# Latent attention's queries from latents by each head's matrix, and a first attention with shorter tiles

**Profile.** How to read it: one execution, slowest core, us unless ns; L and a number is a source line. 1 busy time by engine, 2 the same in 40 slices (tenths; PEclk the granted TensorE clock), 3 DMA queues, 4 the chain that set the end, 5 groups by cost and what they waited for, 6 DMA issues and landing times. The chain is left out here.

```text
span 399.4 us, 9285 instructions; the slowest of 8 cores (392.9 to 399.4 us)
## 1 busy us (share of the span) xinstructions
PE 346.2 (87%) x3548; PEld 273.5 (68%) x3548; DVE 276.0 (69%) x606; ACT 218.7 (55%) x414; POOL 165.2 (41%) x234
## 2 busy tenths in 40 slices
PE   1686996695998999967979998798999999999994
PEld 0334665474885788845878777586767788888884
DVE  4659779749879668847788545968855367665554
ACT  3745566447886679855444964545675465222220
POOL 4426669732532326515754632746953221000000
PEclk9968579779899999989877999999999999999999
DMA  7600000410000000019100001200211010000000
GB/s 165 209 2 1 2 3 0 139 37 1 2 1 0 2 0 2 2 38 302 36 2 2 3 2 25 86 1 4 67 41 37 19 53 1 2 2 26 2 0 29
DMA packets 4606, 13.43 MB, mean 34 GB/s; under 512 B 1289, under 2 KB 1426, under 8 KB 4306
## 3 DMA queue, kind: packets, MB, share of 16 engines
q1 hardware_dynamic: 4562, 12.84, 11.0%
HBM read 12.31 MB, written 0.52 MB: 32 GB/s over the span
## 5 line engine op out<-in xcount | busy, mean ns | idle before, releaser
L1953 ACT ACTIVATE kept_qT<-two_bank 128x512 f32<-128x512 f32 x32 | 19.0, 597 | 45.5 <-PE two_bank L45 45.5
L434 POOL TENSOR_TENSOR kept_x<-one_key_memory,kept_x 128x512 f32<-128x512 f32 x18 | 25.5, 1414 | 28.6 <-ACT one_key_memory L1024 26.4
L1784 DVE TENSOR_TENSOR kept_qT<-two_bank,kept_qT 128x512 f32<-128x512 f32 x32 | 21.8, 690 | 21.8 <-PE two_bank L45 19.8
L827 DVE SCALAR_TENSOR_TENSOR one_key_memory<-one_bank,one_up_b,one_key_memory 128x512 f32<-128x512 f32 x36 | 26.1, 747 | 14.7 <-ACT one_key_memory L1002 11.5
L43 PE MATMUL one_bank<-kept_xnT_high,one_up_high 128*128 128x512 f32 x72 | 30.9, 430 | 5.9 <-DVE one_key_memory L827 5.7
L1603 PEld LDWEIGHTS two_bank<-two_key_memory,kept_qT 128*128 128x128 f32 x256 | 30.6, 192 | 1.4 <-issue 0.3
L1603 PE MATMUL two_bank<-two_key_memory,kept_qT 128*128 128x128 f32 x256 | 31.2, 275 | 0.2 <-DVE kept_x L1797 0.2
L1002 ACT ACTIVATE one_key_memory<-one_bank,one_up_b 128x512 f32<-128x512 f32 x36 | 24.3, 696 | 11.3 <-PE one_bank L45 9.8
L44 PE MATMUL one_bank<-kept_xnT_low,one_up_high 128*128 128x512 f32 x72 | 29.2, 406 | 0.0
L45 PE MATMUL one_bank<-kept_xnT_high,one_up_low 128*128 128x512 f32 x72 | 29.2, 405 | 0.0
L43 PE MATMUL two_bank<-kept_xnT_high,two_up_high 128*128 128x512 f32 x64 | 26.6, 416 | 0.0
(11 more groups left out here) (329 smaller groups left out, 947.4 us busy)
## 6 DMA issues: line engine op xcount, KB each, us to landing
one_up<-in_up SPq DMA_DIRECT2D x3, 768.0 KB, 8.1
two_ao_memory<-in_up SPq DMA_DIRECT2D x4, 512.0 KB, 5.1
two_wout<-in_xout SPq DMA_DIRECT2D x1, 1024.0 KB, 11.7
two_key_memory<-in_down SPq DMA_DIRECT2D x1, 1024.0 KB, 5.9
one_down_memory<-in_down SPq DMA_DIRECT2D x1, 576.0 KB, 6.9
kept_x<-in_x SPq DMA_DIRECT2D x2, 256.0 KB, 6.7
one_r_memory<-in_ctxT SPq DMA_DIRECT2D x1, 512.0 KB, 8.9
two_causal<-in_causal SPq DMA_DIRECT2D x1, 512.0 KB, 3.6
```

The source lines that it names most:

```text
L434: pool.tensor_tensor(rows, weighed[:, n % RING], rows, ALU.add).then_inc(added, 1)
L827: dve.scalar_tensor_tensor(out=prod[:, m % R, hf, :], in0=bank[:, H_BANK + 2 * hf + 1, :], scalar=up_b[:, ei, 2 * hf + 1:2 * hf + 2], in1= ...
L1784: dve.tensor_tensor(hidden[:, m % RING, hf, :], bank[:, H_BANK + 2 * hf + 1, :], first[:, m % RING, hf, :], ALU.mult)\
L1953: act.activation(first[:, m % RING, hf, :], bank[:, H_BANK + 2 * hf, :], ACT.Silu).then_inc(first_ready, 1)
```

**Starting point.**

| | before |
|---|---|
| time, median of 3 runs | 400.72 us (400.34 to 401.05) |
| profiled execution | 401.21 us, span of its slowest core 399.4 us (cores 392.9 to 399.4) |
| busy, share of the span | TensorE 87%, VectorE 69%, ScalarE 55%, GpSimd 41% |
| TensorE busy from 0 to 20 us, 20 to 36, 36 to 68, 68 to 96 | 8.73, 11.12, 27.53, 20.82 us |
| TensorE busy from 124 to 150 us, 150 to 167, 167 to 177.4, 177.4 to 200 | 25.70, 16.57, 6.92, 19.74 us |
| granted clock in these eight stretches | 1.00, 0.79, 0.73, 0.82, 1.00, 1.00, 0.98, 0.86 |
| causal mask's load | issued at 177.38 us, lands 3.6 us later |

**Task.**

```python
# layer 0: 16 heads of 8, on xn = layernorm(x)
Q, K, V = xn @ Wq + bq, xn @ Wk + bk, xn @ Wv + bv
scores = Q K^T / sqrt(8) + 0.3 * log(sigmoid(sines of positions and phases) + 1e-6)
x = x + softmax(scores) V @ Wo + bo
...
# layer 1: 16 heads, latent rank 64, on h = layernorm(x)
latent = einsum('btc,rc->btr', h, basis_w)
core_sym = 0.5 * (core + core.T)
centered = head_residual - head_residual.mean(axis=0, keepdims=True)
head_mats = core_sym[None] / 16 + centered                # 16 x 64 x 64
lt = einsum('btr,hrs->bhts', latent, head_mats)
att = softmax(causal(einsum('bhts,bus->bhtu', lt, latent) / sqrt(64)))
v = h @ v_w.T + v_b
x = x + (att @ v) @ o_w.T + o_b
```

**Modification.** Queries of the latent attention come from the latents: for each pair of heads two products with a 64 x 64 head matrix, in plain 32-bit floats, each in a quarter of TensorE's array, two pairs together in all four quarters. The matrices basis times head, their two parts and the parts of the rows are gone; GpSimd adds the core to all heads in one step. The latents of the first half are made in the first phase, which also does the last expert's output one tick earlier. In the first attention, normalising and transposing behind the cross step come a tick earlier (BODY is 10, not 11), values go to ScalarE alone and into two PSUM banks, the second half's keys to ScalarE, spreading keys is divided anew, and the logarithm and the exponential's table load are put earlier.

```diff
-        BODY, LATER, ADD_LATER = 11, 3, 4
-        LOGITS = (BODY, BODY + 5)
+        BODY, LATER, ADD_LATER = 10, 3, 4
+        LOGITS = (BODY + 1, BODY + 5)
...
-        BY_DVE, BY_ACT, BY_POOL = (range(0, 2), range(2, 3), range(0, 2), range(2, 3)), \
-            (range(3, 4), range(4, 5), range(3, 4), range(4, 5)), (range(5, 6), range(6, HP), range(5, 6), range(6, HP))
+        BY_DVE, BY_ACT, BY_POOL = (range(0, 4), range(0, 1)), (range(4, 5), range(1, 5)), (range(5, HP), range(5, HP))
...
+                (lambda: pool.tensor_tensor(heads, heads, core[:, None, :].broadcast_to([P, H, LR]), ALU.add),))
...
-            def latent_products(hf):
...
-                pe.matmul(bank[:, NEXT_BANK, :], basis, heads[:, hf * HP:(hf + 1) * HP, :], start=True, stop=False)
-                pe.matmul(bank[:, NEXT_BANK, :], basis, core[:, None, :].broadcast_to([LR, HP, LR]), start=False, stop=True).then_inc(latent_done, 1)
...
+            def keys_next(_):
+                pe.wait_ge(next_rows, 1)
+                pe.wait_ge(next_in, 16)
+                for c in range(2):
+                    last = pe.matmul(bank[c * S:(c + 1) * S, NEXT_BANK, :], basis_t, xnT[:, half(0)], start=True, stop=True, tile_position=(0, c * S))
+                last.then_inc(next_keys_done, 1)
+
+            def ask(k):
...
-                product_of_parts(pe, bank[:, H_BANK + n % 4, :], (kept.w_high[:, n, :], kept.w_low[:, n, :]),
-                                 (xnT_high[:, half(0)], xnT_low[:, half(0)])).then_inc(ask_done, 1)
+                for hf in range(2):
+                    n, at = 2 * k + hf, slice(hf * S, (hf + 1) * S)
+                    for c in range(2):
+                        last = pe.matmul(bank[c * S:(c + 1) * S, H_BANK + n % 4, :], heads[at, n + c * HP, :], kept.keys[at, half(0)],
+                                         start=True, stop=True, tile_position=(hf * S, c * S))
+                last.then_inc(ask_done, 1)
...
-            at_ticks(pe, (0, NT, scores), (0, 1, lambda _: project(1)), (0, 1, bias_row), *each(LOGITS[:1], gate_logits),
+            at_ticks(pe, (0, NT, scores), (0, 1, lambda _: project_keys(1)), (0, 2, project_values), (1, 1, lambda _: project_queries(1)),
+                     (0, 1, bias_row), *each(LOGITS[:1], gate_logits),
                      (BODY, 2 * EX, hidden_products),
...
-                     (NEXT + 3, 1, turn_next), (BODY + LATER, 2 * EX, outputs),
-                     (ASK, 2, lambda k: [ask(HP // 2 * k + n) for n in range(HP // 2)]))
+                     (NEXT + 3, 1, turn_next), (NEXT + 4, 1, keys_next),
+                     (BODY + LATER, 2 * EX - 1, outputs), (ASK + 1, 1, lambda _: outputs(2 * EX - 1)),
+                     (ASK, 2, lambda k: [ask(2 * k + n) for n in range(2)]))
...
+            mask_logarithms()
             normalise(1)
-            mask_logarithms()
             queries(0)
             spread_keys(0)
             evacuate_rows(1)
-            spread_keys(1)
-            values(0)
+
+            act.activation(warm[:, :], least[:, :], ACT.Exp)
...
+            def ask_latent(k):
...
+                for hf in range(2):
+                    n, at = 2 * k + hf, slice(hf * S, (hf + 1) * S)
+                    for c, copy in both_copies:
+                        last = pe.matmul(bank[copy, ASK_BANKS[n], :], heads[at, n + c * HP, :], keys_all[at, half(1)],
+                                         start=True, stop=True, tile_position=(hf * S, c * S))
+                last.then_inc(q_done, 2)
...
-            project_keys(0)
-            project_values(0)
-            at_ticks(pe, (0, NT, scores), (WIDE, NT, scores_wide), (1, 1, lambda _: project_keys(1)),
-                     (1, 1, lambda _: project_values(1)), (0, 1, turn_rows), *asks(ask)[0], (2, 1, bias_row),
+            at_ticks(pe, (0, NT, scores), (WIDE, NT, scores_wide), (1, 1, project_keys), (0, 2, project_values), (0, 1, turn_rows),
+                     *((2 + k // 2, 1, lambda _, k=k: ask_latent(k)) for k in range(HP // 2)), (2, 1, bias_row),
```

More of the change, by code:

```diff
@@ L250, in first_layer @@
         LR = S
-        basis, core, core_t = (kept.latent_w[:, n:n + w] for n, w in ((0, D), (D, LR), (D + LR, LR)))
-        heads = kept.latent_w[:, D + 2 * LR:].rearrange("r (h s) -> r h s", s=LR)
+        core, core_t = (kept.latent_w[:, n * LR:(n + 1) * LR] for n in range(2))
+        heads = kept.latent_w[:, 2 * LR:].rearrange("r (h s) -> r h s", s=LR)
+        basis_t = kept.weights[:, SECOND_W[0]:sum(SECOND_W[:2])]
         mx, total, share, above_n = (sb(n, [P, JT]) for n in ("mx", "total", "share", "above_n"))
@@ L372, in _ @@
             for spread in (spread_dve, spread_act, spread_pool):
-                sp.wait_ge(spread, 4)
+                sp.wait_ge(spread, 2)
             sp.dma_start(down, io["down0"][:, :, :]).then_inc(down_in, 16)
@@ L507, in scores @@
                     for spread in (spread_dve, spread_act, spread_pool):
-                        pe.wait_ge(spread, 2 * (s + 1))
+                        pe.wait_ge(spread, s + 1)
                 if i == 0:
@@ L718, in keys, with spread_keys @@
                 dve.tensor_scalar(k_all[:, half(s)], bank[:, K_BANK, :], bk, None, ALU.add).then_inc(k_ready, 1)
[L720 to L727, removed]
+            def spread_keys(s):
                 dve.wait_ge(k_ready, s + 1)
-                for h in BY_DVE[step]:
+                for h in BY_DVE[s]:
                     last = dve.tensor_scalar(kblock[:, h, half(s)], k_all[:, half(s)], head_mask[:, h:h + 1], None, ALU.mult)
@@ L932, in values, with spread_keys, keys @@
                 act.wait_ge(v_done, s + 1)
[L933 to L937, removed]
+                for c in range(2):
+                    into, products = values_of(s, c)
+                    last = act.activation(into, products, ACT.Copy)
+                last.then_inc(values_ready, 1)
+            def spread_keys(s):
                 act.wait_ge(k_ready, s + 1)
-                for h in BY_ACT[step]:
+                for h in BY_ACT[s]:
                     last = act.activation(kblock[:, h, half(s)], k_all[:, half(s)], ACT.Copy, scale=head_mask[:, h:h + 1])
                 last.then_inc(spread_act, 1)
+            def keys(s):
+                act.wait_ge(k_done, s + 1)
+                act.activation(k_all[:, half(s)], bank[:, K_BANK, :], ACT.Identity, bias=bk).then_inc(k_ready, 1)
             def mask_sigmoids():
@@ L1036, in evacuate_next, with evacuate_keys @@
                 act.wait_ge(next_done, 1)
-                act.wait_ge(h_done, 4 * EX)
-                act.activation(xnT_high[:, half(0)], bank[:, NEXT_BANK, :], ACT.Copy).then_inc(next_high, 1)
+                act.wait_ge(logits_done, 1)
+                act.wait_ge(front_low, JT)
                 act.activation(xnT[:, half(0)], bank[:, NEXT_BANK, :], ACT.Copy).then_inc(next_rows, 1)
+            def evacuate_keys(_):
+                act.wait_ge(next_keys_done, 1)
+                act.activation(kept.keys[:, half(0)], bank[:, NEXT_BANK, :], ACT.Copy).then_inc(next_keys, 1)
             def queries_next(n):
-                act.wait_ge(ask_done, n + 1)
-                act.activation(kept.qT[:, n * ST:(n + 1) * ST], bank[:, H_BANK + n % 4, :], ACT.Copy).then_inc(ask_act, 1)
+                act.wait_ge(ask_done, n // 2 + 1)
+                act.activation(kept.qT[:, n * ST:(n + 1) * ST], bank[:, H_BANK + n % 4, :], ACT.Copy, scale=LR ** -0.5).then_inc(ask_act, 1)
             act.wait_ge(warm_set, 1)
@@ L1084, in second_layer @@
         bv_wide, brow, warm = sb("bv_wide", [P, P]), sb("brow", [P, D]), sb("warm", [P, 1])
-        w_high, w_low = kept.w_high, kept.w_low
+        w_high, w_low, keys_all = kept.w_high, kept.w_low, kept.keys
+        heads = kept.latent_w[:, 2 * S:].rearrange("r (h s) -> r h s", s=S)
         query_memory = kept.qT
@@ L1211, in query_of @@
             s, k = (n // HP + 1) % 2, n % HP
-            scale, product = 1.0 if n < HP else KV ** -0.5, bank[:, ASK_BANKS[n], :]
+            scale, product = KV ** -0.5, bank[:, ASK_BANKS[n], :]
             if n // HP != 1:
@@ L1346, in turn_rows, with project_keys @@
                 last.then_inc(t_done, 1)
-            def project_keys(s):
-                wait(pe, row_ready, s)
-                wait(pe, k_ready, s)
+            def project_keys(_):
+                pe.wait_ge(row_ready, 1)
                 for c, copy in both_copies:
-                    last = pe.matmul(bank[copy, O_BANK, :], basis_t, xnT[:, half(s)], start=True, stop=True, tile_position=(0, c * S))
+                    last = pe.matmul(bank[copy, O_BANK, :], basis_t, xnT[:, half(1)], start=True, stop=True, tile_position=(0, c * S))
                 last.then_inc(k_done, 1)
@@ L1357, in project_values @@
                 wait(pe, row_ready, s)
-                wait(pe, v_act, s)
-                wait(pe, v_dve, s)
                 for b in range(B // 2):
@@ L1362, in project_values @@
                     for c, copy in both_copies:
```

(33 more changed lines are left out.)

143 lines of the change are left out of this document (58 added, 85 removed).

**Effect.** The kernel now needs 1.1% more time.

The changed kernel is slower by about 1%: it took 404.01 and 405.87 us, against 400.53 us for the median of four runs of the kernel before (400.07 to 401.05). The ratio is 1.011, with a 95% interval of 1.0064 to 1.0155, about 4 us.

A forecast was written before the change was run, and what follows sets the result against it. TensorE was taken to bound the places changed, except where chains between engines do: opening, drain, seam. The terms summed to about 14 us; 12 was forecast since chains may give some back: 389.0 us, range 382.0 to 396.0.

The forecast's parts named there:

- the drain: End of the first attention: first expert one tick earlier, about 3 us of TensorE's idle time between 68 and 96 recovered.
- The other side that was named: Attention's eight ticks each 1.5 us longer with ScalarE as limit, low-clock quarter passes eating the rest: 403 us; slower, chance 0.05.
- The quarter passes: In that slower case, the new queries' quarter passes at the low clock eat the rest of the gain.
- The opening: Start of the first attention: second scores some 4 us earlier, by reordering keys, queries, values and logarithm; 3 us kept.
- The experts' term: Experts' stretch, TensorE always busy: latent products of 2.2 and 2.0 us go, key passes of about 1.1 come; 3 us less.
- The queries' other terms: Outside the experts: cheaper query passes about 1 us; at the seam, hidden outputs 2, key product 1, cheaper queries 1.
- the first phase: A pair of heads' queries costs about 1.1 us against six passes before: about 1 us less.
- the seam: Between the layers: last outputs hidden behind queries, about 2 us; key product gone, about 1; cheaper queries behind it, 1.

**Why the prediction was wrong.**

**The main cause: the shorter tile made the first attention longer.** The forecast was 389 us and the kernel took 404 to 406, against 400.5 before. With the whole shorter tile undone (the cross step, what follows it and the first expert back at their old ticks and in their old places in each engine's list), and the new opening and the new queries kept, the kernel took 0.9834 of the time before (393.65 and 396.07 us). With it, the ratio is 1.011. So it costs about 2.8%, some 11 us of 400, and the rest of the change gains 1.7%. Two things make it up:

- The ticks grew. From the first tile's output to the fifth it was 29.4 us (median over the cores), before 22.5, with the tile undone 22.7. VectorE was busy 24.6 us of it, with the tile undone 18.9: VectorE fills these ticks. In the old ticks the cross step used rows normalised a tick before; in the new it uses rows of the same tick, stands behind the bias and maximum of a later tile, and meets GpSimd's long operations there. In the tick from 49.4 to 57.5 us on core 6 its two short operations took 1.86 us beside GpSimd's addition of the core to all heads and 1.87 beside its subtraction, instead of 0.28 or 0.29 undisturbed. Between the first and the fifth output the cross step's operations took 7.9 us, for three tiles, with the tile undone 3.8, for two: 4 of the 6.7 us. The next output's normalisation is behind them on VectorE, and TensorE waits for that (1.93 us at 57.81). With the first expert put back at its old tick and the long ticks left, the ratio is still 1.0063; against the undone tile's 0.9834 the long ticks cost about 2.3%. About half of that, 1.2%, comes back when the cross step and what follows it go a tick later with the lists left as changed (0.9945).
- The first expert stood in the way of the last tile. Its twelve passes, from 76.48 to 81.66 us and most of them at the low clock (0.43 us a pass), precede the last tile's values in TensorE's order; that tile's output feeds the router's product, which precedes the second expert. From the seventh output to the last it was 9.1 us instead of 4.6. The second expert came 11.0 us after the first instead of 4.9. With the router moved behind the second expert and all else as changed, the ratio went from 1.011 to 0.9964. With the router behind the second expert an earlier first expert was thus worth about 1% (1.0063 against 0.9964), and the router's place cost 1.5%. The net loss of 0.5% (1.011 against 1.0063) is within the intervals of the two.

**The step that failed** is the drain: "the first expert starts one tick earlier", and of 28 us with 20.82 busy, "I take about 3 us of that idle time as recovered". It counted the tick as a fixed length and the idle time as free. The first expert did start 3.0 us earlier than before (78.2 against 81.2), but with the tile undone it started at 78.7 as well, from the new opening, and the experts ended 2.8 us later than before (164.3 against 161.5; undone 155.6). From 68 to 96 us TensorE was busy 22.08 of 28 us on the core shown, 1.3 more than before, but at a granted clock of 0.62 against 0.82. What held the ticks was VectorE with the cross step, fed by ScalarE in the same tick and stopped by GpSimd, and not TensorE's idle time.

**The other side that was named came out in time and not in mechanism.** It gave 403 us from ticks 1.5 us longer, with ScalarE as the limit. The seven steps from the first tile's output to the last did grow, from 5.1 us to 7.0 each (49.2 us in all against 35.6), but ScalarE was busy only 10.30 of 20 us in the stretch from 56 to 76, and it takes both halves of the values in the kernel with the tile undone too, which is faster than before. With its two norms moved back behind the exponentials the kernel got no faster, 407.69 and 409.47 us against 401.2 to 404.94 of the kernel before beside it. The quarter passes ate nothing: four pairs of heads took 1.95 us at a granted clock of 1.00 in sixteen passes, four to a pair, where eight passes and 1.1 us a pair had been counted.

**The opening was right in direction and under-sized.** It was put at 3 us. The second scores were to come 4 us earlier, and moved from 27.97 to 21.52, 6.5 us. With the queries alone in the old opening the first expert came at 83.7 us and the ratio was 0.9958; with the new opening added and the ticks old, at 78.7 us and 0.9834; the first tile's output moved from 41.9 to 37.1. The opening, with its new division of keys and values, is worth about 5 us.

**The experts' term was right.** Three us were expected from the products of basis and head matrices gone from among the experts; the experts' stretch went from 80.4 to 76.8 us with the queries alone, 3.6.

**The queries' other terms were too large.** With 1 us in the first phase and 4 at the seam, all that the new queries should bring summed to 8 us; alone they brought 0.42%, about 1.7. Part went where nothing had been counted: the first expert started 2.5 us later (83.7 against 81.2; single cores lie between 76.7 and 83.4 before and 81.9 and 86.2 after), all of it behind the fourth tile's output (58.1 against 58.3). GpSimd's one addition of the core to all heads takes 2.37 us at that place. That this addition is the cause is inferred; it was not moved alone.

The other five us of those terms did not come. Three were to come out of the first layer's end, from cheaper queries and from the last outputs hidden behind them: from the end of ScalarE's last work on an expert's first products to VectorE's last addition it was 12.2 us before and 12.3 with the new queries. In the kernel with the tile undone the last additions start at 166.56, right behind VectorE's evacuation of the second group's queries, so they do not hide behind it; what else holds this end was not tried. One us was to come at the seam, from the key product gone. There the second layer's first addition to its scores waits for the load of the causal mask, which is issued as the barrier ends. Of the undone tile, core 6:

```profile
175.11 1.22 DVE L1642 TENSOR_TENSOR two_scored<-two_bank,two_causal 128x1024 f32<-128x1024 f32 x1 [3.97 <-DMA two_causal<-in_causal]
```

From the barrier's end to this addition it is 4.8 us as a median over the cores, before 4.8 too. The mask's load took 3.5 to 5.9 us from core to core with the tile undone, where the prediction took 3.6 from one core. The last us was to come behind that addition: from it to the end it was 216.4 us before and 216.1 with the queries alone.

**What stays open**: how the long ticks divide between ScalarE's and GpSimd's changed lists. With the cross step one tick later and the lists left as changed the ratio is 0.9945, with VectorE's cross step put ahead of the bias as well 0.9894, with all undone 0.9834; in the undone tile VectorE's place makes no difference (0.9831). The intervals of neighbouring steps overlap. Open too is what TensorE's lower clock around the first experts added.

**What to carry to other kernels.**

A stage put one tick earlier saves a tick only if what it reads was made in an earlier tick; when it reads what another engine makes in the same tick, it joins two links of a chain, and eight ticks can lose more than the one that was saved, above all on an engine that is already busy for most of the tick. Before work is moved ahead of a drain, look at what stands behind it in the same engine's order: an early expert that holds up the last tile, whose result an item ahead of the next expert needs, comes back as a wait twice as long as the gain. And idle time in a stretch is no reserve until the wait that ends last in it is known: here the busy share told of 7 us of it, and the 3 us counted on did not come.

**What the runs showed of the hardware.**

A VectorE operation with two inputs in SBUF can take several times as long beside a long GpSimd one: the cross step's multiplication and addition of 128x128 took 0.28 to 0.29 us undisturbed, and in the changed kernel the addition took 1.87 us, from 53.89 to 55.76, while GpSimd's subtraction ran from 53.66 to 55.62. Its end follows GpSimd's. In the kernel with the tile undone the multiplication started at 53.21, 0.1 us before GpSimd's subtraction, and took 0.28; the addition started at 53.53, behind the subtraction's start, and took 1.87. The Trainium skill, "SBUF — State Buffer", section "SBUF: two separate sides", says that these two engines share a pair of ports, and that whichever of a two-input VectorE operation and a GpSimd operation reading SBUF starts first holds it for its whole instruction while the other is blocked; the trace agrees, with these numbers. That the tick and the order of the lists decide how often they meet was not expected: all sixteen cross operations took 10.8 us in the changed kernel, 7.5 with the tile undone and 6.7 before, while sixteen of 0.29 would be 4.6.
